# Cross-attention and feed-forward blocks on one core: the prologue reordered, magnitudes in pieces, and unread matmuls added

**Profiler page.** The page is one execution under the profiler, slowest core; times in us unless marked ns, Lnnn a source line. Parts: engine busy times, 40 slices in busy tenths (PEclk is TensorE's granted clock), DMA queues, the critical chain, the costliest instruction groups (busy, mean ns, idle before and its releaser), DMA issues.

```text
span 363.2 us, 6019 instructions
## 1 busy us (share of the span) xinstructions
PE 291.7 (80%) x2082; PEld 143.3 (39%) x2082; DVE 289.9 (80%) x598; ACT 190.6 (52%) x331; POOL 121.1 (33%) x184
## 2 busy tenths in 40 slices
PE   2129899798898988893786667888889798999994
PEld 1012334244343433331364434544547534444441
DVE  2609967978878899998999795888897497888885
ACT  3202358677888777872565335667665243333332
POOL 2742404152835436863368831222220100000000
PEclk9999858899999999999889998999999999999998
DMA  4797566648566000430000200000000000000000
GB/s 114 222 279 226 131 184 221 193 147 234 158 173 202 10 5 2 129 107 0 1 0 3 101 15 2 2 1 2 0 2 2 2 1 1 14 14 14 31 15 29
DMA packets 34950, 27.14 MB, mean 75 GB/s; under 512 B 3000, under 2 KB 34248, under 8 KB 34664
## 3 DMA queue, kind: packets, MB, share of 16 engines
q1 hardware_dynamic: 34920, 26.75, 24.3%
HBM read 19.27 MB, written 8.20 MB: 76 GB/s over the span
## 4 chain that ended last, share of the span: by engine, by line
PE 47%; DVE 30%; issue 9%; ACT 5%; DMA 4%; POOL 3%; SPq 2%; ACTq 0%; DVEq 0%; POOLq 0%
PE PS L1367 13%; PE PS L1112 7%; DVE m L757 5%; PE PS L1157 5%; PE PS L1141 3%; DVE recip_z L773 3%; DVE m L932 3%; DVE qst L933 3%; PE PS L1285 3%; DMA cs<-in_ctx 2%; PE PS L1314 2%; PE PS L1410 2%; PE PS L1081 2%; DVE amax L890 2%; DVE stats L736 1%
## 5 line engine op out<-in xcount | busy, mean ns | idle before, releaser
L757 DVE TENSOR_REDUCE m<-PS 128x2 f32<-128x512 f32 x128 | 80.8, 682 | 24.5 <-PE PS L1112 24.1
L544 ACT ACTIVATE wide<-PS 128x512 f32<-128x512 f32 x128 | 68.9, 597 | 23.7 <-PE PS L1141 22.9
L1112 PE MATMUL PS<-kst,qst 64*128 64x256 bf16 x256 | 51.1, 308 | 5.4 <-DVE m L757 5.1
L1157 PE MATMUL PS<-wide,vz 128*32 128x256 f32 x512 | 42.9, 409 | 1.8 <-ACT ozs L566 1.5
L709 ACT ACTIVATE hr<-hr 128x512 f32<-128x512 f32 x32 | 20.2, 630 | 40.1 <-DVE hr L998 40.1
L1141 PE MATMUL PS<-qst,kst 64*128 64x256 bf16 x256 | 35.8, 286 | 0.7 <-ACT wide L544 0.4
L1112 PEld LDWEIGHTS PS<-kst,qst 64*128 64x128 bf16 x256 | 18.3, 100 | 40.7 <-DVE m L757 25.2
L1367 PE MATMUL PS<-w1f,xt 128*128 128x512 f32 x64 | 32.8, 594 | 0.0
L1367 PE MATMUL PS<-w2f,xt 128*128 128x512 f32 x64 | 32.7, 592 | 0.0
L998 DVE TENSOR_TENSOR hr<-PS,wide 128x512 f32<-128x512 f32 x32 | 22.1, 689 | 9.2 <-PE PS L1367 8.3
L1042 DVE SCALAR_TENSOR_TENSOR acc<-hr,gates,acc 128x256 f32<-128x256 f32 x56 | 27.0, 481 | 1.2
(11 more groups left out here) (142 smaller groups left out, 528.6 us busy)
## 6 DMA issues: line engine op xcount, KB each, us to landing
qst<-qk_rows SPq DMA_DIRECT2D x7, 512.0 KB, 4.0
kst<-qk_rows SPq DMA_DIRECT2D x7, 512.0 KB, 5.4
qk_rows<-parts SPq DMA_DIRECT2D x8, 384.0 KB, 2.8
qk_rows<-parts SPq DMA_DIRECT2D x8, 256.0 KB, 3.1
qk_rows<-parts SPq DMA_DIRECT2D x8, 128.0 KB, 3.1
gate_mask<-in_mask_rows SPq DMA_DIRECT2D x1, 1024.0 KB, 7.2
w1f<-in_w_t SPq DMA_DIRECT2D x1, 1024.0 KB, 7.7
w2f<-in_w_t SPq DMA_DIRECT2D x1, 1024.0 KB, 8.2
```

The costliest lines, as they stand in the source:

```text
L544: act.activation(prob[:, u % 4, 2 * F * e:2 * F * (e + 1)], PS[:, RING + n % RING, :], ACT.Exp, scale=SCALE0).then_inc(S["prob_ready"], 1)
L757: dve.tensor_reduce(m32[:, :, e, pr], PS[:, n % RING, :].rearrange("p (w s) -> p w s", w=2), AX.X, ALU.max, negate=True).then_inc(S["s_max ...
L1112: mm = pe.matmul(PS[:, n % RING, tt * F:(tt + 1) * F], qst[head, z, pr, tt * P:(tt + 1) * P], kst[head, z, pr, :], start=True, stop=True)
L1157: mm = pe.matmul(PS[32 * j:32 * j + 32, 6, what * F:(what + 1) * F], w[:, c0:c0 + 32], p, start=(g == 0), stop=(g == 7), skip_group_check= ...
```

**Starting point.**

- median of 3 runs: 361.69 us
- profiled execution: its time / its span: 365.0 us / 363.2 us
- TensorE busy (matmul): 291.7 us, 80%
- VectorE busy: 289.9 us, 80%
- ScalarE busy: 190.6 us, 52%
- GpSimd busy: 121.1 us, 33%
- mean granted TensorE clock: 0.959
- end of the chain, by engine: PE 47%, DVE 30%, issue 9%, ACT 5%, DMA 4%

**Task.**

```python
x = x + tanh(g_xattn[0]) * L0_xattn(layernorm(x), ctx, mask, mask)
x = x + tanh(g_ffn[0])   * L0_ffn(layernorm(x))
x = x + tanh(g_xattn[1]) * L1_xattn(layernorm(x), ctx, ctx)
x = x + tanh(g_ffn[1])   * L1_ffn(layernorm(x))

def L0_xattn(target, source, tm, sm):        # 16 heads of 8 rows, 256 x 256 scores
    q, k, v = Wq @ target + bq, Wk @ source + bk, Wv @ source + bv
    dot  = einsum('bhdt,bhds->bhts', q, k) / sqrt(8)
    mask = tm[:, :, :, None] * sm[:, :, None, :]
    dot  = mask * dot - (1 - mask) * 1e6
    return einsum('bhts,bhds->bhdt', softmax(dot) * mask, v)

def weight_quant(w):                          # in L0_ffn, for w1 and w2
    scale = 1 / clip(mean(abs(w)), 1e-5)
    return clip(round(w * scale), -1, 1) / scale
```

**Patch.**

`EARLY` is 3: `x` and `ctx` of blocks 1 and 2 now come in one early transfer each, and those of blocks 3 to 7 are issued after the stores of the parts of blocks 0 and 1. All constant rows are stored at the start. VectorE takes the statistics of blocks 3 to 7 later, at i = 1, GpSimd splits blocks 0 to 2 in its first loop, and later `norm_x` move from before the first to before the fifth row maximum. At i = 2 both projections come ahead of the loop, followed by 6 fp32 matmuls that nobody reads, and each step of i = 2 and part of i = 3 has 2 shorter ones. In each of the 64 head pairs `scores_less_max` first computes two products over all 128 rows in the bank of the next score, and overwrites them. ScalarE sums the magnitudes of the two weights in 8 pieces of 512 columns instead of two of 2048, and a `tensor_reduce` adds them.

```diff
@@ -239,7 +240,7 @@
         LAST = NB + 3
         K_PLACE, MAXIMA_PLACE, V_PLACE, Z_PLACE = 1, 2, 3, 5
         RECIP_AT = 12
-        APART = 2
+        APART, EARLY, AWAKE = 2, 3, 6
 
         def k_place(i):
             return K_PLACE if i > APART else 0
...
@@ -272,8 +273,8 @@
                  (bq[:, :], bq_in.rearrange("(p a) -> p a", a=1)), (bk[:, :], bk_in.rearrange("(p a) -> p a", a=1)))
             load("ld_ctx", (cs[:, 0, :], ctx_in[0]))
             load("ld_mask", (mask_f[:, :], mask_rows))
-            load("ld_x1", (xs[:, 1, :], x_in[1]))
-            load("ld_ctx1", (cs[:, 1, :], ctx_in[1]))
+            load("ld_x1", (xs[:, 1:EARLY, :], x_in[1:EARLY].rearrange("b p f -> p b f")))
+            load("ld_ctx1", (cs[:, 1:EARLY, :], ctx_in[1:EARLY].rearrange("b p f -> p b f")))
             def store_free_rows(z):
 
                 for w in range(2):
...
@@ -282,20 +283,18 @@
                                  .broadcast_to([H0, D0, (SLOTS - NT) * F])).then_inc(S["free_stored"], 16)
 
             store_free_rows(0)
+            store_free_rows(1)
             sp.wait_ge(S["mask_ready"], 1)
             sp.dma_start(mask_less_one, mask_b[:, :]).then_inc(S["st_mask"], 16)
-            load("ld_x2", (xs[:, 2:NB, :], x_in[2:NB].rearrange("b p f -> p b f")))
             load("ld_const", (ident[:, :], c_ident), (src_mask[:, :, :], mask_cols),
                  (g_raw[:, 0:2], bcast(g_xattn, P)), (g_raw[:, 2:4], bcast(g_ffn, P)),
                  (swap_z[:, :, :], c_swap), (slot_of[:, :], c_slot))
             load("ld_v", (wv[:, :], wv_t), (bv[:, :], bcast(bv_in, P)))
             sp.wait_ge(S["st_mask"], 16)
-            sp.wait_ge(S["free_stored"], 32)
+            sp.wait_ge(S["free_stored"], 64)
 
             def store_masks(b):
 
-                if b == 1:
-                    sp.wait_ge(S["free_stored"], 64)
                 if b >= 2:
                     sp.wait_ge(stacked(b - 2), stacked_count(b - 2))
                 sp.dma_start(qk_rows[b % 2, 1, :, NT, :].rearrange("(h d) t -> d h t", d=D0)[1:4],
...
@@ -310,6 +309,10 @@
 
                     src = bass.AP(both.tensor, both.offset, [list(both.ap[0]), [far * F, 2], [1, first * F]])
                     sp.dma_start(dst[:, :, n0 * F:(n0 + first) * F], src).then_inc(S["stored"], 16)
+                if b == 0:
+                    load("ld_x2", (xs[:, EARLY:NB, :], x_in[EARLY:NB].rearrange("b p f -> p b f")))
+                if b == 1:
+                    load("ld_ctx2", (cs[:, EARLY:NB, :], ctx_in[EARLY:NB].rearrange("b p f -> p b f")))
 
             def load_stacks(b):
                 sp.wait_ge(S["stored"], 48 * (b + 1))
...
@@ -347,17 +353,14 @@
                     store_parts(i)
                 if i < NB:
                     load_stacks(i)
-                if i == 0:
-                    store_free_rows(1)
-                    load("ld_ctx2", (cs[:, 2:NB, :], ctx_in[2:NB].rearrange("b p f -> p b f")))
                 if i == 2:
                     load("ld_late", (causal[:, :], c_causal), (head_of[:, :], c_head), (iota_e[:, :], c_iota))
                 if i == 3:
                     load("ld_gate", (gate_mask[:, :, :], bcast(mask_rows, P)))
                 if i == 4:
-                    load("ld_w", (w1f[:, :, :], w1_t.rearrange("(c p) h -> p c h", p=P)))
+                    load("ld_w1", (w1f[:, :, :], w1_t.rearrange("(c p) h -> p c h", p=P)))
                 if i == 5:
-                    load("ld_w", (w2f[:, :, :], w2_t.rearrange("(c p) f -> p c f", p=P)))
+                    load("ld_w2", (w2f[:, :, :], w2_t.rearrange("(c p) f -> p c f", p=P)))
                 if i == 6:
                     load("ld_rest", (b1[:, :], bcast(b1_in, P)), (b2[:, :], bcast(b2_in, P)),
                          (rw[:, :, :], router_w.rearrange("(c p) e -> p c e", p=P)), (rb[:, :], bcast(router_b, P)),
...
@@ -439,13 +442,15 @@
 
             for b in range(NB):
                 rstd_of(0, b, "ln_mv", b + 1, "ln_rstd")
-                if b in (1, 3):
-                    split(b // 2)
+                if 1 <= b < EARLY:
+                    split(b - 1)
+                if b == EARLY - 1:
+                    split(b)
             link(pool.memset(vaug[:, :, :, :], 0.0))
             link(pool.memset(vaug[:, :, :, D1:D1 + 1], 1.0))
 
             for i in range(NB + 6):
-                if 2 <= i < NB:
+                if EARLY <= i < NB:
                     split(i)
                 if i >= 6:
                     rstd_of(1, i - 6, "mv1_ready", i - 5, "rstd1")
...
@@ -507,13 +512,13 @@
 
         @block.scalar
         def _(act):
-            def sum_magnitudes(w, src):
-
-                act.wait_ge(S["ld_w"], 32)
-                if w:
-                    act.wait_ge(S["w1_abs"], w)
-                act.activation(hr[:, :, :].rearrange("p a b -> p (a b)"), src[:, :, :].rearrange("p a b -> p (a b)"),
-                               ACT.Abs, accum_out=wsum[:, w:w + 1]).then_inc(S["w1_abs"], 1)
+            def sum_magnitudes(w, src, j):
+
+                act.wait_ge(S[("ld_w1", "ld_w2")[w]], 16)
+                piece = slice(512 * j, 512 * j + 512)
+                act.activation(hr[:, :, :].rearrange("p a b -> p (a b)")[:, piece],
+                               src[:, :, :].rearrange("p a b -> p (a b)")[:, piece],
+                               ACT.Abs, accum_out=wsum[:, w, j:j + 1]).then_inc(S["w_abs"], 1)
 
             def evac_q(b):
                 act.wait_ge(S["k_ps" if b <= APART else "q_ps"], b + 1)
...
@@ -591,6 +596,8 @@
                         evac_oz(at[0])
                     if i < NB and u == k_place(i) + 2:
                         middle_parts(i)
+                    if i in (6, 7) and u % 2:
+                        sum_magnitudes(i - 6, (w1f, w2f)[i - 6], u // 2)
                     if i == NB and u == 1:
                         evac_weight_sums()
                     if 3 <= i < NB + 3 and u == MAXIMA_PLACE:
...
@@ -778,6 +781,7 @@
 
             def weight_scales():
                 dve.wait_ge(S["wtotal_ready"], 1)
+                link(dve.tensor_reduce(wtotal[:, :], wpieces[:, :, :], AX.X, ALU.add))
                 link(dve.tensor_scalar(wmean[:, :], wtotal[:, :], 1.0 / (HID * F), EPS_Q, ALU.mult, ALU.max))
                 dve.tensor_scalar(mean127[:, :], wmean[:, :], 1.0 / 127.0, None, ALU.mult)
                 dve.reciprocal(wscale[:, :], wmean[:, :]).then_inc(S["wscale_done"], 1)
...
@@ -825,8 +829,7 @@
             dve.wait_ge(S["ld_x1"], 16)
             stats_of(0, 1, "ln_mv")
             norm_x(1)
-            dve.wait_ge(S["ld_x2"], 16)
-            for b in range(2, NB):
+            for b in range(2, EARLY):
                 stats_of(0, b, "ln_mv")
             link(dve.memset(vz[:, :, :, :], 0.0))
             for r in range(4):
...
@@ -835,9 +838,14 @@
                 last = dve.memset(block[:, :, :, D0 * (r ^ 1):D0 * (r ^ 1) + D0], 1.0)
             last.then_inc(S["zero_v"], 1)
             for i in range(NB + 5):
-                if 1 <= i < NB - 1:
-                    norm_x(i + 1)
+                if i == 1:
+                    norm_x(2)
+                    dve.wait_ge(S["ld_x2"], 16)
+                    for b in range(EARLY, NB):
+                        stats_of(0, b, "ln_mv")
                 for k in range(16):
+                    if k == 4 and 2 <= i < NB - 1:
+                        norm_x(i + 1)
                     if 2 <= i < NB + 2:
                         row_max(i - 2, k)
                     if i >= 5 and k == (1 if i == LAST else RECIP_AT):
...
@@ -1137,6 +1145,10 @@
                 if n >= RING:
                     pe.wait_ge(S["prob_ready"], n - RING + 1)
                 z, pr, head = b % NSTACK, pair(u), slice(64 * e, 64 * e + 64)
+                if e == 0:
+                    for st in range(2):
+                        pe.matmul(PS[:, RING + n % RING, st * F:(st + 1) * F], kst[:, z, pr, st * P:(st + 1) * P],
+                                  qst[:, z, pr, :], start=True, stop=True)
                 for st in range(2):
                     mm = pe.matmul(PS[:, RING + n % RING, st * F:(st + 1) * F],
                                    kst[head, z, pr, st * P:(st + 1) * P], qst[head, z, pr, :],
...
@@ -1186,11 +1198,19 @@
                     mm = pe.transpose(PS[:, 7, c * P:(c + 1) * P], xr[:, b % 2, c * P:(c + 1) * P], ident[:, :])
                 mm.then_inc(S["a_ps"], 1)
 
+            def stay_awake(n, bank):
+                pe.matmul(PS[:, bank, 0:n], wq[:, :], cs[:, 0, 0:n], start=True, stop=True)
+
             for i in range(LAST + 1):
+                if i == 2:
+                    project_q(i)
+                    project_k(i)
+                    for n in range(AWAKE):
+                        stay_awake(F, RING + n % RING)
                 for u in range(NP):
-                    if u == 0 and i < NB:
+                    if u == 0 and i < NB and i != 2:
                         project_q(i)
-                    if u == k_place(i) and i < NB:
```

(40 more changed lines are left out.)

**After the run.** The edit cost 2.5% of the run time.

The changed kernel takes 370.57 us, the median of 4 runs (368.79 to 372.27). Its ratio to the kernel before is 1.0247, with a 95% interval of 1.0203 to 1.029: it is slower, by about 9 us. The kernel before, run beside it, had a median of 363.85 us; the ratio leaves out its disturbed runs, which is why it is larger than the quotient of the two medians. The profiled execution of the changed kernel took 370.46 us, with a span of 368.7 us, against 363.2 us before.

A forecast was written before the change was run, and what follows sets the result against it. Transfers at the start, then TensorE at a low clock, were taken to bound the first attention. 361.7 - 12.5 (gains 4.5 + 5 + 2 + 1) + 8.5 (products) gave about 357.5 us, range 349 to 366 us.

The forecast's parts named there:

- the 12.5 us of gains: Summed gains in the first attention and the magnitudes: 4.5 + 5 + 2 + 1 = 12.5 us.
- the reordered transfers: Start of first attention: bulk ctx copy out of the way, first row maximum near 23.5 us, gain about 4.5 us.
- 5 + 2 for the clock: First attention: unread matmuls keep TensorE's clock high; about 5 us up to 57 us, about 2 from the 70-80 us dip.
- 1 for the magnitudes: Magnitudes in pieces may give 1 us.
- 8.5 us for the products: Two full-row products per pair: 14 us of TensorE time, part hidden in idle time, 8 to 9 us counted as added.
- The other side: Whole kernel: clock rises no earlier, 14 us of products paid less 5.5 us, near 370 us; slower by over 2%: 0.17.

**Why the prediction was wrong.**

The forecast was 357.5 us, within 349 to 366, and the measured time is 370.57 us (ratio 1.0247 to the kernel before). The main cause of the slower time is the two unread products over all rows in each of the 64 head pairs. Without them the changed kernel took 362.75 us, ratio 0.9997 (0.9931 to 1.0064), and with them it took 370.57; in the traces they put off the last reciprocal of the softmax sums in the first attention (block 7) by 10.5 us, from 166.82 to 177.34 us (7.24 us behind the kernel before, at 170.10). Put alone into the kernel before, they made it 377.93 us (ratio 1.0398, 1.0225 to 1.0572).

The step that failed is the 12.5 us of gains: 4.5 for the reordered transfers, 5 + 2 for the clock, 1 for the magnitudes. The sum took them off and added 8.5 us for the products. All of the change but the products gave 0.1 us by the ratio, within 2.4 us either way, and the products, with whatever clock they bring, cost 7.8 us by the medians and 9.0 by the ratios. So 5.5 us of gains for transfers and magnitudes were nothing measurable, and 1.5 us for products less clock were 8 to 9.

- **The clock's gain was added as a term of 7 us: this failed.** Unread matmuls were to keep TensorE's clock high from the start. The mechanism was right: the granted clock was 1.00 from 50 us, against 0.64 from 50 to 60 us before, and the dip near 70 us was gone. But the products that raise it also fill the time, and without any product it was 1.00 from 60 to 160 us all the same. From the first score less its maximum (`scores_less_max`) to the first reciprocal of the softmax sums the traces took 34.8 us before (45.40 to 80.20), 32.5 without any product, 32.6 with products in the 8 pairs of block 0 alone, which had the clock at 1.00 from 50 us and took 361.93 us, and 35.8 (44.06 to 79.85) with all products. So some 2.3 us came without them, and the clock that they bring gives back their price in 8 pairs and no more. And in the kernel with all products and three constants issued later the clock did not fall at 42 us at all, and this stretch took 34.6 us: by these traces the fall is worth 1.2. The loss had also been read from an execution that was not typical. The trace of the kernel before took 365.0 us with a mean granted clock of 0.959; of the 12 of its other executions in the later comparisons that took 360.1 to 363.5 us, 11 had 0.976 or 0.977. Yet the sum started from 361.7 us. So part of the 7 us may not have been there to gain in a median launch; no trace of such a launch is kept that would show how much. The Trainium skill, "TensorE: Matmul & The Clock Gate", section "Part 1: The HAM clock gate (the "warmup" mystery)", says that the throttled level is the default and that activity releases it; the trace agrees: after TensorE's wait for the maxima, from 40.4 to 44.06 us, the granted clock is 0.50 from 42 to 46 us.
- **The price of the products: right in size by luck, wrong in its working.** The prediction read 0.10 us for one score matmul and put 64 x 2 x 0.11 = 14 us of TensorE time against it, of which 8.5 would count. Two products took 0.22 to 0.33 us of the chain, near the 0.22 assumed. But the score matmuls use 64 rows each, and those on the lower and on the upper rows ran beside each other: 0.54 us for all 8 of a pair. Two products over all rows stand between them, end one of the two overlaps, and cost about 0.1 us at each change between half and full rows. A pair with nothing else in between went from 1.12 to 1.76 us of TensorE, 0.64 us more and not 0.22. VectorE's two maxima take 2 x 0.68 us, so TensorE became the bound, busy 19.46 of 20 us from 80 to 100 us against 18.01 without products, and a block took 17.4 us instead of 16.0 without them and 15.0 before. Only 3 of 8 pairs paid 0.64; where another matmul already stood between the scores the price was about 0.2. That is some 23 us of TensorE time for 64 pairs (an estimate: 3 x 0.64 + 5 x 0.2 us in each of 8 blocks), not 14, and a smaller part of it counted than was thought. With products of equal columns over 64 rows a pair took 1.34 us, and the seven blocks behind the first took 93.3 us, against 97.5 with full rows and 90.6 with none: 4.2 of the 6.9 us lost there are the price of the full rows. The Trainium skill, "TensorE: Matmul & The Clock Gate", section "Part 3: Packing small matmuls — row/col tiling", says that matmuls on different row groups run concurrently in the array; the traces agree, with scores on the lower and the upper rows 0.01 us apart in the chain.
- **The reordered transfers: right at the first step, wrong behind it.** With the bulk copies out of the way the prediction put the first row maximum at 23.5 us, 4.5 us earlier; it came at 22.09, 6.0 us earlier. It took this as a gain at the end. But the maxima of block 0 go back through DRAM on the queue that also carries the stacks of block 2 and three late constants, and these were issued hardly earlier than before (the stacks at 34.27 us instead of 36.28, the last constant at 38.3 instead of 38.8). The maxima, turned 5.6 us earlier, now stood behind them: their store was issued at 38.8 us although they were turned at 35.6, and took 3.44 us instead of 1.55, so that the next stage, the scores less their maximum, started only 1.3 us earlier. With the three late constants out of its way the store started at 36.42 us, took 4.24, and the next stage came at 42.70 instead of 44.06; yet the kernel took 371.6 us.
- **The magnitudes in pieces, 1 us:** not measured by themselves. They are part of what was neutral.
- **The other side was near.** The strongest counter-case was 370 us, from a clock that rises no earlier, products paid in full at 14 us, and 5.5 us of transfers and pieces gained. The time came there, but by another way: the clock rose, the 5.5 us did not come, and the products cost 8 to 9 us net of the clock.

In the traces all of the change but the products moved the last reciprocal from 170.10 to 166.82 us, 3.3 us that the times don't show. The two traced executions lie on opposite sides of their medians, 365.0 us against 361.69 for the kernel before and 360.07 against 362.75 without products, so the 3.3 us may be no more than the difference between executions; no run here separates the two.

**What to carry to other kernels.**

A matmul over all rows between matmuls on halves of the rows costs its own columns and the overlap of its neighbours, and little more than its columns where that overlap is already broken; price it by the distance between two fixed points of the chain with and without it, not by its own duration. Fillers that keep the clock up earned nothing here: in 8 pairs they gave back what they cost, and in the 56 behind them they cost 8.6 us (370.57 less 361.93). Read in the granted clock where they stop helping, and stop there. Read a gain of the clock from an execution whose time is near the median that the sum starts from. An earlier start is worth what is left of it after the next trip that shares its queue: ask which transfers did not come earlier with it.

**What had not been expected of the hardware.**

- Unread fp32 matmuls before and among the first scores bring TensorE to its full speed early (a projection takes 0.60 us at 31.2 us with them and 1.22 us at 30.9 without), but the speed is lost again in the wait that ends at 44.06 us; from 42 to 46 us the granted clock reads 0.50. The time is the same with and without them, 370.57 and 370.65 us.
- The granted clock of a stretch alone doesn't tell the speed early in a run: from 30 to 40 us the kernel without these matmuls reads 1.00, and its projection takes 1.22 us all the same, so a duration has to be read beside it.
- A store of 16 KB (the maxima of block 0) took 1.55 us in the kernel before and 3.44 to 4.38 us in the changed kernel and the runs made from it, right behind the stacks of block 2, two transfers of 512 KB. The Trainium skill, "DMA: Bandwidth & Descriptors", section "Latency and other measured facts", gives the access latency of HBM as 0.2 us on average and 2 us at high load. The stores here took 1.9 to 2.8 us more under load, so the least of them is near that difference and the largest above it; that this latency is their cause no run here shows.
